# All chunks of x loaded at once in the prologue of a graph layer, with the order check behind the last chunk

### Which function is being tuned?

```python
edge_index = jnp.stack([src, dst])
xn = _layernorm(x, axis=-1)
x = x + gnn(xn, edge_index, edge_type, W_rel, W_self, bias) + mix(xn, W_qkv, ...)
x = x + ffn(_layernorm(x, axis=-1), ...)
# gnn:
xw = jnp.einsum('nd,rdh->nrh', x, W_rel)
agg = jax.ops.segment_sum(xw[src, edge_type], dst, num_segments=6250)
out = relu(agg + x @ W_self + bias)
```

### What does the change do?

Each of the seven chunks has a buffer: five in the ring of gathered blocks, two in a new tensor that later holds weights. The sync queue issues all chunks' loads first and the load of all of dst behind them. A small load on ScalarE's queue brings the first elements of the rows of dst. GpSimd clears the last chunk's padding at the start. The order check moves behind the last chunk on VectorE, and the statistics of chunk 5 stand earlier. The loads of the mixing weights also wait for a table store, as they share space with its buffer.

```diff
@@ -45,7 +45,7 @@
 EPS_LN, EPS_DIV, EPS_NORM = 1e-5, 1e-7, 1e-12
 Z = 4.3
 CH = 7
-XBUFS = TBUFS = 4
+XBUFS, TBUFS = 7, 4
 NEB = -(-E // P)
 RH = R // 4
 REL_LOADS = H * R // RH
@@ -159,14 +159,16 @@
         zeros = sb("zeros", [P, 512])
         eps_ln = sb("eps_ln", [P, 1])
         wr = sb("wr", [P, 3, H, R, D], F16)
-        wown = sb("wown", [P, H, 2 * D])
+        own_f = sb("own_f", [P, 13 * 2 * D])
+        own_h = own_f[:, :].bitcast(F16)
+        wkq16 = own_h[:, 0:6 * 2 * D].rearrange("p (w h c) -> p w h c", w=3, h=H)
+        wown16 = own_h[:, 6 * 2 * D:12 * 2 * D].rearrange("p (w h c) -> p w h c", w=3, h=H)
+        wkq = own_f[:, 6 * 2 * D:8 * 2 * D].rearrange("p (h c) -> p h c", h=H)
+        wown = own_f[:, 8 * 2 * D:10 * 2 * D].rearrange("p (h c) -> p h c", h=H)
         wvo = wown[:, :, 0:D]
-        wkq16 = sb("wkq16", [P, 3, H, 2 * D], F16)
-        wown16 = sb("wown16", [P, 3, H, 2 * D], F16)
-        wkq = sb("wkq", [P, H, 2 * D])
+        ew1 = own_f[:, 10 * 2 * D:12 * 2 * D].rearrange("p (h e c) -> p h e c", h=H, e=EX)
+        sw1 = own_f[:, 12 * 2 * D:13 * 2 * D].rearrange("p (h c) -> p h c", h=H)
         m1 = sb("m1", [P, H, D])
-        sw1 = sb("sw1", [P, H, D])
-        ew1 = sb("ew1", [P, H, EX, EH1])
         sw2 = sb("sw2", [P, H, P])
         ew2 = sb("ew2", [P, EX, EH2])
         sw3 = sb("sw3", [P, D])
@@ -214,16 +216,16 @@
         def chunk(flat, width):
             return flat.rearrange("p (a b) -> p a b", b=width)
 
-        xc = [chunk(ring_f[:, j * CH * D:(j + 1) * CH * D], D) for j in range(XBUFS)]
-        ring_h = ring[:, :, :].rearrange("p a b -> p (a b)")
+        xc = [chunk(ring_f[:, j * CH * D:(j + 1) * CH * D], D) for j in range(5)]
+        xc += [chunk(own_f[:, j * CH * D:(j + 1) * CH * D], D) for j in range(2)]
         s_h, s_h2 = (own[:, :, :, :].rearrange("p a b c -> p (a b c)") for own in (s_hi, s_lo))
         work_h = work[:, 12:12 + CH, :].rearrange("p a b -> p (a b)").bitcast(F16)
-        tabc = [chunk(own, 2 * D) for own in (ring_h[:, 2 * XBUFS * CH * D:2 * (XBUFS + 1) * CH * D],
+        tabc = [chunk(own, 2 * D) for own in (own_h[:, 4 * CH * D:6 * CH * D],
                                               s_h[:, 0:2 * CH * D], s_h2[:, 0:2 * CH * D], work_h)]
         work_f = work[:, :, :].rearrange("p a b -> p (a b)")
         rows = work_f[0:ROWS, 0:ROW].bitcast(I32)
         steps = hot[:, :, :].rearrange("p a b -> p (a b)")[0:ROWS, 0:ROW]
-        assert ROW <= 12 * D and (XBUFS + 1) * CH <= TB
+        assert ROW <= 12 * D and 5 * CH <= TB and 3 * CH * D <= 13 * 2 * D
         wr_f = wr[:, :, :, :, :].rearrange("p a b c d -> p (a b c d)").bitcast(F32)
         src_w, dst_w, typ_w, srcf_w = (wr_f[0:HALVES, j * FETCH:(j + 1) * FETCH] for j in range(4))
         src_g, dst_g, typ_g = (own[:, 0:HALF].bitcast(I32) for own in (src_w, dst_w, typ_w))
@@ -235,6 +237,7 @@
         rstd = sb("rstd", [P, 2, CH])
         nbias = sb("nbias", [P, 2, CH])
         heads = sb("heads", [P, 1], I32)
+        firsts = sb("firsts", [P, 1], I32)
         ec = sb("ec", [P, 8])
         ei = sb("ei", [P, 2], I32)
         rfb = sb("rfb", [ROWS, HALVES])
@@ -268,7 +271,7 @@
         B5, B6, B7 = banks[5:8]
 
 
-        names = """search_in consts_in x_in0 x_in1 x_in2 x_in3 weights_in mixing_in bias_in rel_in0 rel_in1 pad_made edges_pad
+        names = """search_in consts_in x_in0 x_in1 x_in2 x_in3 x_in4 x_in5 x_in6 firsts_in weights_in mixing_in bias_in rel_in0 rel_in1 pad_made edges_pad
             rows_in next_in tail_in order_done ln_done ln_scaled sd_ready xn_ready hi_ready lo_ready tab_out0 tab_out1 tab_out2 tab_out3 rf_ready rf_wide
             row_ready row_got start_ready spans_ready places_made edges_got edges_kf srcf_ready turned turned_k turned_s prep_dve
             prep_act rel_lo mixw_pe idx_ready keys_ready hot_ready blocks_used hi_done lo_done w_done xg_in
@@ -306,8 +309,6 @@
         def _(sp):
             sp.dma_start(ident[:, :], c_ident).then_inc(s["search_in"], 16)
             sp.dma_start(group_c[:, :], c_group).then_inc(s["search_in"], 16)
-            sp.dma_start(rows, dst.rearrange("(r c) -> r c", c=ROW)).then_inc(s["rows_in"], 16)
-
 
             def ln_in(c):
                 own, first = xc[c % XBUFS], c * CH * P
@@ -325,15 +326,12 @@
 
             def ln_out(c):
                 sp.wait_ge(s["lo_ready"], c + 1)
-                if c + XBUFS < NC_P:
-                    ln_in(c + XBUFS)
                 sp.dma_start(table[c * CH * P:(c + 1) * CH * P, :].rearrange("(p j) d -> p j d", j=CH),
                              tabc[c % TBUFS]).then_inc(tab_out[c % TBUFS], 16)
 
-            ln_in(0)
-            ln_in(1)
-            ln_in(2)
-            ln_in(3)
+            for c in range(NC_P):
+                ln_in(c)
+            sp.dma_start(rows, dst.rearrange("(r c) -> r c", c=ROW)).then_inc(s["rows_in"], 16)
             for c in range(NC_P):
                 ln_out(c)
             sp.dma_start(post_c[:, :], c_post).then_inc(s["consts_in"], 16)
@@ -347,6 +345,7 @@
                   .then_inc(rel_in[k % 2], 16)
 
             sp.wait_ge(s["order_done"], 1)
+            sp.wait_ge(tab_out[0], STORES[0] * 16)
             sp.dma_start(wq_s, w_qkv.rearrange("(h p) c -> p h c", p=P)).then_inc(s["mixing_in"], 16)
             sp.dma_start(wo_s, w_out.rearrange("(h p) c -> p h c", p=P)).then_inc(s["mixing_in"], 16)
             sp.dma_start(wown[:, :, D:2 * D], w_self.rearrange("(h p) c -> p h c", p=P))\
@@ -494,6 +493,10 @@
             pool.iota(places, [[1, HALF - MASKED]], base=MASKED, channel_multiplier=0,
                       allow_small_or_imprecise_dtypes=True).then_inc(s["places_made"], 1)
 
+            pool.wait_ge(s["idx_ready"], 6)
+            pool.wait_ge(s["places_made"], 1)
+            pool.memset(xc[LAST_X][96:P, :, :], 0.0).then_inc(s["pad_made"], 1)
+            pool.wait_ge(s["pad_made"], 1)
             pool.iota(iota16[:, :], [[1, PAIRS]], base=0, channel_multiplier=0,
                       allow_small_or_imprecise_dtypes=True).then_inc(s["consts_in"], 1)
 
@@ -517,10 +520,6 @@
                                         bounds_check=E - FETCH, oob_is_err=False).then_inc(s["edges_got"], 16)
             for c in range(1, NC_P):
                 ln_pool(c)
-                if c == LAST_X:
-                    pool.wait_ge(s["lo_ready"], c + 1)
-                    pool.memset(xc[c][96:P, :, :], 0.0).then_inc(s["pad_made"], 1)
-                    pool.wait_ge(s["pad_made"], 1)
             pool.wait_ge(s["turned_s"], 5)
             for buf in range(TBUFS):
                 pool.wait_ge(tab_out[buf], STORES[buf] * 16)
@@ -631,6 +630,8 @@
         @block.scalar
         def _(act):
             with nc.allow_non_contiguous_dma(reason="the first edge of each row"):
+                act.dma_start(firsts[0:ROWS, :], dst.rearrange("(r c) -> r c", c=ROW)[:, 0:1])\
+                  .then_inc(s["firsts_in"], 16)
                 act.dma_start(heads[0:ROWS - 1, :], dst.rearrange("(r c) -> r c", c=ROW)[1:ROWS, 0:1])\
                   .then_inc(s["next_in"], 16)
             for k, (own, full) in enumerate(((dst_g, dst), (src_g, src), (typ_g, etype))):
@@ -871,10 +872,10 @@
             hv = slice(0, HALVES)
             first_col = group_c[hv, 2 * BLOCKS:2 * BLOCKS + 1]
             is_bwd, anchor, base_node, shift, span = (half_c[hv, j:j + 1] for j in range(5))
-            dve.wait_ge(s["rows_in"], 16)
-            dve.tensor_copy(rfb[:, :], rows[:, 0:1].to_broadcast([ROWS, HALVES])).then_inc(s["rf_ready"], 1)
             dve.wait_ge(s["search_in"], 32)
             dve.wait_ge(s["idx_ready"], 6)
+            dve.wait_ge(s["firsts_in"], 16)
+            dve.tensor_copy(rfb[:, :], firsts[0:ROWS, 0:1].to_broadcast([ROWS, HALVES])).then_inc(s["rf_ready"], 1)
             link(dve.tensor_scalar(is_bwd, first_col, float(T * GN), None, ALU.is_ge))
             link(dve.scalar_tensor_tensor(anchor, is_bwd, float(-(T - 1) * GN), first_col, ALU.mult, ALU.add))
             link(dve.scalar_tensor_tensor(base_node, is_bwd, float(-T * GN), first_col, ALU.mult, ALU.add))
@@ -915,13 +916,6 @@
                 link(dve.scalar_tensor_tensor(win[hv, j, BWD:FWD], is_bwd, none, fwd[:, BWD:FWD], ALU.mult, ALU.add))
             ln_stats(4)
             ln_scale(3)
-            dve.wait_ge(s["next_in"], 16)
-            link(dve.memset(steps[:, ROW - 1:ROW], 0.0))
-            link(dve.tensor_tensor(steps[:, 0:ROW - 1], rows[:, 1:ROW], rows[:, 0:ROW - 1], ALU.subtract))
-            link(dve.tensor_tensor(steps[0:ROWS - 1, ROW - 1:ROW], heads[0:ROWS - 1, :],
-                                   rows[0:ROWS - 1, ROW - 1:ROW], ALU.subtract))
-            link(dve.tensor_reduce(ec[0:ROWS, 0:1], steps, AX.X, ALU.min))
-            dve.tensor_scalar(bad[0:ROWS, 0:1], ec[0:ROWS, 0:1], 0.0, None, ALU.is_lt).then_inc(s["order_done"], 1)
             link(dve.memset(half_c[hv, 4:5], FAR))
             dve.wait_ge(s["spans_ready"], 1)
```

(15 more changed lines are left out.)

### What did one profiled run look like?

The page is one execution under the profiler, slowest core; times in us unless marked ns, Lnnn a source line. Parts: engine busy times, 40 slices in busy tenths (PEclk is TensorE's granted clock), DMA queues, the critical chain, the costliest instruction groups (busy, mean ns, idle before and its releaser), DMA issues.

```text
span 2259.7 us, 52994 instructions
## 1 busy us (share of the span) xinstructions
PE 1966.5 (87%) x18203; PEld 1617.1 (72%) x18203; DVE 1246.9 (55%) x4418; ACT 720.7 (32%) x1811; POOL 1664.3 (74%) x1750
## 2 busy tenths in 40 slices
PE   0369898888988889989999998998999999999898
PEld 0247676666666668878787787887787787787786
DVE  6666556545555655554554555455456455545543
ACT  4533223322322332332332333333233233333323
POOL 4677777777777777777777777777777777777771
PEclk9979999999999999999999999999999999999998
DMA  7655445444544544444444444444444444444441
GB/s 238 216 148 155 135 136 145 140 134 139 148 136 138 148 133 123 139 127 119 137 127 121 138 125 122 135 129 122 127 137 123 127 136 123 127 129 130 127 126 38
DMA packets 156393, 305.40 MB, mean 135 GB/s; under 512 B 37042, under 2 KB 99995, under 8 KB 155854
## 3 DMA queue, kind: packets, MB, share of 16 engines
q0 software_dynamic: 80912, 223.59, 35.5%
q1 hardware_dynamic: 73603, 78.44, 10.8%
q10 hardware_dynamic: 1630, 0.04, 0.0%
HBM read 270.00 MB, written 31.96 MB: 134 GB/s over the span
## 4 chain that ended last, share of the span: by engine, by line
PE 50%; POOL 22%; issue 10%; DVE 8%; DMA 7%; ACT 2%; POOLq 0%; DVEq 0%; SPq 0%; ACTq 0%
POOL ring L553 21%; PE bank L1483 13%; PE bank L1464 12%; PE bank L1486 6%; DMA ring<-table,idx_now 5%; PE bank L1478 3%; PE bank L1640 2%; PE bank L1543 2%; PE bank L1619 1%; PE bank L1635 1%; DVE hot L1085 1%; PE bank L1665 1%; PE bank L1662 1%; PE bank L1631 1%; PE bank L1663 1%
## 5 line engine op out<-in xcount | busy, mean ns | idle before, releaser
L553 POOL DMA_INDIRECT ring<-table,idx_now x1675 | 1615.0, 964 | 504.0 <-issue 461.4
L1464 PE MATMUL bank<-hot,ring 128*128 128x256 f16 (+10 forms) x9392 | 778.9, 236 | 137.4 <-DMA ring<-table,idx_now 103.4
L1464 PEld LDWEIGHTS bank<-hot,ring 128*128 128x128 f16 x9392 | 670.5, 98 | 214.0 <-issue 69.7
L1085 DVE TENSOR_SCALAR hot<-iota,key_now,hot_v 128x272 f16<-128x272 f16 (+8 forms) x1711 | 505.4, 347 | 17.6 <-PE bank L1464 1.7
L1483 PE MATMUL bank<-wr,s_hi 128*128 128x256 f16 x3072 | 364.8, 279 | 0.0
L1483 PEld LDWEIGHTS bank<-wr,s_hi 128*128 128x128 f16 x3072 | 308.6, 100 | 57.8 <-issue 10.6
L718 ACT ACTIVATE s_hi<-bank 128x512 f16<-128x512 f32 x392 | 212.0, 593 | 272.2 <-PE bank L1464 269.8
L1106 DVE SCALAR_TENSOR_TENSOR s_lo<-s_hi,bank 128x512 f16<-128x512 f16 x392 | 250.5, 679 | 32.3 <-ACT s_hi L718 31.9
L1486 PE MATMUL bank<-wr,s_lo 128*128 128x256 f16 x1536 | 183.3, 273 | 0.0
L1124 DVE SCALAR_TENSOR_TENSOR u_g<-bank,x_g 128x256 f32<-128x256 f32 x48 | 20.2, 421 | 295.6 <-PE bank L1486 295.6
L1486 PEld LDWEIGHTS bank<-wr,s_lo 128*128 128x128 f16 x1536 | 150.2, 98 | 17.5
(11 more groups left out here) (268 smaller groups left out, 2059.5 us busy)
## 6 DMA issues: line engine op xcount, KB each, us to landing
ring<-table,idx_now POOLq DMA_INDIRECT x1675, 2.8
work<-table SPq DMA_DIRECT2D x49, 128.0 KB
xnt_d<-work SPq DMA_DIRECT2D x49, 128.0 KB
xnt_g<-xnt_d SPq DMA_DIRECT2D x49, 128.0 KB
q2nt_d<-work SPq DMA_DIRECT2D x49, 128.0 KB, 2.3
work<-q2nt_d SPq DMA_DIRECT2D x49, 128.0 KB
x_g<-x SPq DMA_DIRECT2D x48, 128.0 KB
u_d<-u_g SPq DMA_DIRECT2D x48, 128.0 KB
```

Of the source, the lines that this page charges most:

```text
L553: pool.indirect_dma_start(ring[:, b, :], None, own, bass.IndirectOffsetOnAxis(ap=idx_now[:, parity, b:b + 1], axis=0), oob_is_err=False)\
L1085: dve.tensor_scalar(hot[:, b % OH, 0:w], iota16[:, lo * R:hi * R], key_now[:, b:b + 1], hot_v[:, b % BLOCKS:b % BLOCKS + 1], ALU.is_equal, ...
L1464: last = mm(banks[2 * (q % 2) + h][:, (l - q * BANK_N) * R:(r - q * BANK_N) * R], ring[:, b, part * D + h * P:part * D + (h + 1) * P], hot ...
```

### How long did it take before?

| | before |
|---|---|
| median of three runs | 2259.94 us (2258.63 to 2262.05) |
| profiled execution: time, span | 2261.31 us, 2259.7 us |
| TensorE matmul busy | 1966.5 us (87%) |
| GpSimd busy | 1664.3 us (74%) |
| VectorE busy | 1246.9 us (55%) |
| ScalarE busy | 720.7 us (32%) |

### What did the forecast say?

VectorE was taken to set the prologue's pace. 5 to 6 us at the search plus about 3 us of waits made 8 to 9 us; less 1 or 2 us at the row, 7.5 us: 2252.5 us, range 2246 to 2258.5 us.

### Did it help?

The kernel needs nearly the same time, 0.36% less.

| | before | after |
|---|---|---|
| median, eight runs each side by side | 2261.38 us (2258.63 to 2263.84) | 2252.96 us (2248.87 to 2257.43) |
| ratio, 95% interval | | 0.9964 (0.9955 to 0.9974) |
| profiled execution: span | 2259.7 us | 2253.0 us |
| TensorE matmul, GpSimd, VectorE, ScalarE busy | 1966.5, 1664.3, 1246.9, 720.7 us | 1968.4, 1663.5, 1245.1, 722.7 us |

The kernel became 8.4 us faster by the medians, and no engine does less work. The chain of waits after, in its first 110 us, has these two pieces in place of the earlier trace rows; the columns are the same.

A forecast was written before the change was run, and what follows sets the result against it.

The forecast's parts named there:

- Idle time goes, work stays: VectorE in the prologue: its work stays the same, only idle time goes, and the edge keys begin earlier than 66.06 us.
- The edge keys as the gate, with all behind sliding: Prologue: the gain is how much earlier VectorE begins the edge keys, then at 66.06 us; what comes after only slides along.
- The order check as work that is only moved: VectorE's prologue: the order check goes behind the last chunk, moved and not removed, so VectorE's work stays the same.
- 5 to 6 us from the search's earlier start: Start of VectorE's search: a small load of first elements replaces the wait for all of dst until 10.85 us.
- About 3 us from waits for x: Further on in VectorE's prologue: waits of 1.36 us and 1.43 us for x vanish, with some waiting for later chunks.
- 1 or 2 us lost at the fetched row: VectorE's wait for the search's row, 3.14 us before: seven chunks and dst on the queues beside it cost 1 or 2 us.
- The strongest way to the other side: Fetched row lands only behind all seven chunks, about 28 us; later stages give back the 3 us; time about 2263 us.

### Why was the prediction right?

**What made the kernel faster.** GpSimd's row of 1675 gathers starts 9.3 us earlier, at 75.64 us instead of 84.93 us, and that row runs without a pause: from first to last gather it took 2129.1 to 2131.4 us in all twelve kernels that gather full tables, and no wait within it was longer than 0.3 us in the changed kernel. TensorE, which sums the gathered blocks, waited for them more than for anything else (88.7 us in 53 waits between 300 us and 2200 us). The median fell by 8.4 us. That the start sets the time was shown by moving it alone: with the first gather held 5.7 us longer the kernel took 2258.26 us, while with 4.4 us more of VectorE's weight work and the gathers left in place it took 2254.14 us in the same rounds (0.9977 and 0.9964 of the time before; the change itself 0.9964). The delay cost 3 to 4 us and not all of its 5.7 us; where the rest was made up is open. Over all eleven kernels that were timed against the one before and gather full tables, the gain in time, from -1.6 us to 13.3 us, follows the first gather's move within 3.5 us, where a ratio's interval alone is 2 to 3 us either way.

**Idle time goes, work stays.** That was right. The busy times of all engines are within 0.3% of before, and VectorE began its edge keys 9.6 us earlier, where 7.5 us were forecast. Along VectorE's timelines 4.8 us of this come from the row that the search fetches, 2.8 us from waits for x and 0.6 us from a wait for ScalarE. About 1.3 us come from a term that the forecast left out: ahead of the keys GpSimd's subtractions held VectorE for 8.9 us before and for 7.6 us after. That these differ so little is luck.

**The edge keys as the gate, with all behind sliding.** The gate was one step off. The first gather waits for two things: the flag that VectorE computes behind the keys, and the landing of the last chunk's table part, which goes from ScalarE over GpSimd's subtraction to a store. Before, the store was last (the copy ahead of the gathers waited 5.55 us for it); after, the flag is. Both moved by about as much as the keys, the flag from 83.04 us to 74.01 us and the start of the last subtraction from 75.08 us to 64.16 us, so the sum came out; that the store moved along with the keys is luck, as the forecast did not look at it. With the check put back in its old place the keys kept 3.6 us of the gain, the store moved back, the first gather stood at 84.83 us, and the time was 0.9999 of before. The relation weights, which the prediction saw on the chain, are not what the end waits for: with two of the subtractions on VectorE the weights were ready 5 us earlier, the first gather came 0.7 us earlier, and the time stayed at 0.9969.

**The order check as work that is only moved.** This was undervalued: with seven buffers its place is worth the whole gain (0.9999 with the check put back). Early, it waits for dst, which lands at 40 us behind seven chunks, and 8.5 us of it stand ahead of the last chunks' statistics, so that GpSimd runs dry for 12.45 us (13.01 us in the kernel before).

**5 to 6 us from the search's earlier start.** VectorE could begin at 3.33 us, when the constants had landed, and not only at 4.98 us. The index was ready at 6.42 us instead of 13.03 us, 6.6 us earlier, but the row that it fetches landed only 4.8 us earlier. Alone, in the kernel before, the small load brought 0.13%, about 3 us, as the wait for the row grew from 3.14 us to 6.50 us.

**About 3 us from waits for x.** The waits of 1.36 us and 1.43 us are gone. The buffers do more than that, since they let chunk 5's statistics stand early: with the new order on four buffers these waited 11.79 us for x, and the kernel took 1.0007 of before. So the terms do not add up one by one: the small load alone and the buffers with the late check alone bring 0.13% each, the small load with either of the other two nothing, and all three 0.36%.

**1 or 2 us lost at the fetched row.** The size was right: the row came 10.5 us behind its request instead of 8.7 us. But VectorE's wait for it is not what the time hangs on: with 3.5 us of other work put into the wait, the time stayed at 0.9965, as VectorE was then held for 6.59 us by GpSimd's subtractions. Whether a row that lands earlier would bring something was not tried. The strongest way to the other side, a row that lands behind all chunks at 28 us, did not come: it landed at 18.14 us, ahead of dst at 40 us.

### What carries over to other kernels?

Look for an engine whose work runs without a pause to near the end, and ask what its first instruction waits for: time saved in a prologue counts only as far as that moves. Where two things release it, an experiment that moves one of them shows little, and parts of a change that are worth little alone can be worth all of it together. Work that is "only moved" along an engine's queue also moves what other engines are fed with.

### What did the runs show of the hardware?

VectorE instructions with two tensor inputs wait for a GpSimd subtraction that is running. In the changed kernel a `TENSOR_TENSOR` on 46x2 elements took 3.54 us beside a subtraction from 42.62 us to 46.20 us, while `BATCH_NORM_STATS2`, with one tensor input, took 2.38 us beside one from 47.98 us to 51.55 us, as it does alone. With clears in place of the subtractions the slow ones took 0.16, 0.15, 2.56 and 0.23 us instead of 2.46, 3.54, 5.83 and 3.36 us; the first and the third of them ran beside a clear. The Trainium skill, "SBUF — State Buffer", section "Who interferes with whom", says that a VectorE instruction with two inputs in SBUF contends with a GpSimd instruction that reads SBUF and not with one that only writes it. The traces agree.

One tensor input does not always save an instruction: with the statistics put ahead of the wait for the row, a `TENSOR_SCALAR` on 46x4 elements, 0.16 us elsewhere, took 3.25 us beside a subtraction from 42.73 us to 46.32 us. It works the other way too. GpSimd's subtraction takes 3.57 us, but took 5.62 us in the kernel before where it met VectorE's two-input key instruction, which ran from 67.50 us to 70.06 us, and 4.39 us in the changed kernel where it began at 56.96 us within the first key instruction, a `TENSOR_SCALAR` that ran from 56.49 us to 57.90 us. Within the same instruction a clear took 2.76 us instead of 1.59 us.

In the prologue the waits for subtractions cost the changed kernel about 12 us of VectorE's time in four instructions (2.46, 3.54, 5.83 and 3.36 us, which take 0.16, 0.15, 2.56 and 0.23 us without it). It cannot simply be had back: the kernel in which VectorE does two of the subtractions itself, in 2 us each, gained only when the last store moved with them.
